# Tokens first in the DMA queue, layer 0 prepared in four chunks, query rows loaded instead of set, and a new order

**Trace summary.** How to read it: one execution, slowest core, us unless ns; L and a number is a source line. 1 busy time by engine, 2 the same in 40 slices (tenths; PEclk the granted TensorE clock), 3 DMA queues, 4 the chain that set the end, 5 groups by cost and what they waited for, 6 DMA issues and landing times.

```text
span 557.6 us, 11952 instructions; the slowest of 8 cores (546.2 to 557.6 us)
## 1 busy us (share of the span) xinstructions
PE 468.3 (84%) x4808; PEld 250.7 (45%) x4808; DVE 390.9 (70%) x694; ACT 364.8 (65%) x553; POOL 154.1 (28%) x397
## 2 busy tenths in 40 slices
PE   0686859979999998699979988898899998988766
PEld 0564426634664564264312222344344555755545
DVE  7327947596699339967588997989886768387033
ACT  1336446855958874389866675878779886866721
POOL 3646412244315324312200000123221355122210
PEclk9998959988999999699979897999898998898969
DMA  6156963002200052500410000000170400300000
GB/s 90 32 139 176 206 78 57 3 1 74 46 1 4 2 114 41 109 5 2 94 21 4 2 2 1 2 4 1 44 131 2 87 3 22 67 4 11 3 1 9
DMA packets 37519, 23.68 MB, mean 42 GB/s; under 512 B 5992, under 2 KB 35928, under 8 KB 37464
## 3 DMA queue, kind: packets, MB, share of 16 engines
q1 hardware_dynamic: 37464, 22.92, 20.5%
HBM read 13.58 MB, written 8.91 MB: 40 GB/s over the span
## 4 chain that ended last, share of the span: by engine, by line
PE 54%; DVE 22%; ACT 10%; issue 6%; DMA 4%; POOL 4%; SPq 0%; POOLq 0%; DVEq 0%; ACTq 0%
DVE NM L1270 17%; PE PS L998 17%; PE PS L1099 9%; PE PS L976 7%; ACT EXPS L1133 6%; PE PS L948 6%; PE PS L1109 4%; PE PS L921 4%; DMA KS<-scratch_parts 2%; PE PS L1021 2%; PE PS L1029 1%; PE PS L964 1%; DMA scratch_parts<-PARTS 1%; PE PS L1041 1%; ACT L1133 1%
## 5 line engine op out<-in xcount | busy, mean ns | idle before, releaser
L1270 DVE TENSOR_REDUCE NM<-PS 128x2 f32<-128x1024 f32 (+1 forms) x248 | 283.0, 1182 | 54.1 <-PE PS L948 27.3
L1133 ACT ACTIVATE EXPS<-PS 128x1024 f32<-128x1024 f32 (+1 forms) x280 | 238.4, 905 | 76.5 <-PE PS L976 74.9
L998 PE MATMUL PS<-EXPS,V 128*32 128x256 f32 (+2 forms) x1984 | 135.2, 391 | 1.5 <-POOL EXPS L1524 1.4
L976 PE MATMUL PS<-QS,KS 64*128 64x256 bf16 (+2 forms) x992 | 105.7, 286 | 24.3 <-ACT EXPS L1133 12.4
L948 PE MATMUL PS<-KS,QS 64*128 64x512 bf16 (+3 forms) x544 | 99.7, 384 | 19.3 <-DVE NM L1270 7.5
L976 PEld LDWEIGHTS PS<-QS,KS 64*128 64x128 bf16 x992 | 34.0, 96 | 99.2 <-ACT EXPS L1133 34.7
L998 PEld LDWEIGHTS PS<-EXPS,V 128*32 128x32 f32 x1984 | 52.1, 112 | 43.2 <-issue 25.1
L1540 POOL CAST CT<-NM 128x8 bf16<-128x8 f32 (+2 forms) x44 | 8.4, 191 | 200.1 <-DVE NM L1284 102.8
L1099 PE MATMUL PS<-HID,W 128*128 128x256 f32 x228 | 56.4, 405 | 0.0
L948 PEld LDWEIGHTS PS<-KS,QS 64*128 64x128 bf16 x544 | 26.6, 97 | 63.5 <-DVE NM L1270 24.2
L1099 PEld LDWEIGHTS PS<-HID,W 128*128 128x128 f32 x228 | 45.2, 203 | 9.2 <-ACT HID L1118 1.3
(11 more groups left out here) (126 smaller groups left out, 460.0 us busy)
## 6 DMA issues: line engine op xcount, KB each, us to landing
KS<-scratch_parts SPq DMA_DIRECT2D x16, 192.0 KB, 4.1
scratch_parts<-PARTS SPq DMA_DIRECT2D x15, 192.0 KB, 2.1
QS<-scratch_parts SPq DMA_DIRECT2D x14, 192.0 KB, 4.4
scratch_parts<-PARTS SPq DMA_DIRECT2D x18, 128.0 KB, 2.0
KS<-scratch_parts SPq DMA_DIRECT2D x4, 384.0 KB, 9.3
scratch_parts<-PARTS SPq DMA_DIRECT2D x3, 384.0 KB, 5.5
scratch_parts<-PARTS SPq DMA_DIRECT2D x17, 64.0 KB, 1.7
KS<-key_rows SPq DMA_DIRECT2D x4, 256.0 KB, 7.8
```

The source lines that it names most:

```text
L976: last = pe.matmul(ring_bank(s, BANK, e)[:, i * n * P:(i + 1) * n * P], KS[at, par, 2 * g + q, kt * P:(kt + 1) * P], QS[at, par, 2 * g + q ...
L998: last = pe.matmul(to[32 * j:32 * j + 32, (lo - a0) * P:na * P], V[:, l % 2, kt, VW * h:VW * h + 32], exps(l, u, g, kt)[:, j, :], start=(k ...
L1133: act.activation(planes, both_banks(of, many * w).rearrange("p e (q n) -> p e q n", q=many), ACT.Exp)\
L1270: dve.tensor_reduce(least, both_banks(of, many * n).rearrange("p e (q n) -> p e q n", q=many), AXX, ALU.max, negate=True).then_inc(sm["v_r ...
```

**Old kernel.**

| | us |
|---|---|
| median of 3 runs | 559.56 |
| the profiled execution | 559.31 |
| its span on core 6, the slowest | 557.6 |
| PE busy / DVE busy / ACT busy | 468.3 / 390.9 / 364.8 |

**Task.**

```python
x = x + 0.5 * ffn(layernorm(x))          # layer 0
x = x + attn(layernorm(x))               # layer 1: 16 heads of 8, ALiBi bias, no mask
x = x + 0.5 * ffn(layernorm(x))          # layer 2, same weights as layer 0

def ffn(x):
    h = rms(x, n1_w)
    q, k, v = rms(h @ wq.T, qn_w), rms(h @ wk.T, kn_w), h @ wv.T     # per head
    a = softmax(where(causal, q @ k.T * 8 ** -0.5, -inf)) @ v @ wo.T
    x = x + a (features 0 to 31 set to zero)
    y = rms(x, n2_w); w = top 2 of softmax(y @ gate_w.T), normalized
    moe = sum over four experts of w[e] * expert[e](y)               # gelu and silu MLPs
    return x + moe (features 0 to 31 set to zero)
```

**Modification.**

- Layer 0 is prepared in four chunks of two tiles instead of two, two and four.
- The step clear is gone. Two loads rows00 and rows01 (256 KB each) bring the extra query rows from DRAM, with zeros in them. The row of shares moved to another place of query_rows.
- The first loads are put in a fixed order (FIRST).
- p_rstd of layer 0 may only run behind the p_split of chunk 0 or 1 on POOL.
- plan() takes the time of a transfer from its bytes, 165 KB per us, and lets small ones (turn, m_x) pass beside the large.
- plan() takes EVEN off a max or score step for each such step whose PSUM banks are still held. RELUCTANCE, CUT_RELUCTANCE and URGENCY have other values.

```diff
-PREP = {0: [(0, 2), (2, 2), (4, 4)], 1: DONE[0], 2: DONE[1]}
+PREP = {0: [(0, 2), (2, 2), (4, 2), (6, 2)], 1: DONE[0], 2: DONE[1]}
...
-LOADS = ["x0", "vectors", "w_early", "heads"] + [f"x{c}" for c in range(1, len(PREP[0]))] + \
-        ["keys00", "keys01", "shares"] + LATE
+FIRST = ["x0", "vectors", "w_early", "x1", "heads", "x2", "x3"] + [f"{k}0{e}" for k in ("keys", "rows") for e in range(2)] + ["shares"]
+LOADS = FIRST + LATE
...
-URGENCY = {('clear',): 2154.7, ('diag', 0): 3812.4, ('diag', 2): 1516.7, ('draw',): 531.1, ('evac', 0): -1721.9,
+URGENCY = {('diag', 0): 4495.4, ('diag', 2): 733.9, ('draw',): -795.2, ('evac', 0): -2184.8, ('evac', 1): -1786.2,
...
-RELUCTANCE = 604.66
+RELUCTANCE = 904.94
...
-CUT_RELUCTANCE = 329.49
+CUT_RELUCTANCE = 462.31
+
+EVEN = 821.27
...
+KB_US = 165.0
+SMALL = ("turn", "m_x")
+LANDING_US = 1.8
...
-    step(("clear",), ("v", 8.8, []))
...
-            step(("p_rstd", l, c), ("g", 0.63 + 0.16 * n, [("g", ("p_stats", l, c))]))
+            later = [("g", ("p_split", 0, min(c, 1), w, 3)) for w in range(2)] if l == 0 else []
+            step(("p_rstd", l, c), ("g", 0.63 + 0.16 * n, [("g", ("p_stats", l, c))] + later))
...
-            if (l, w) == (0, 0):
-                free.append(("v", ("clear",)))
...
+    for n, name in enumerate(FIRST):
+        way["d", ("load", name)] = 1e6 - 1e3 * n
...
-            op = max(can, key=lambda o: way[o] - shy * changes[o])
+            op = max(can, key=lambda o: way[o] - shy * changes[o] - (EVEN * held.get(o[1][0], 0) if e == "t" else 0.0))
...
                         for e in range(2):
                             pe_waits.wait_ge(f"d_keys{par}{e}", sm, 16)
-                            if l == 1:
-                                pe_waits.wait_ge(f"d_rows{par}{e}", sm, 16)
-                        pe_waits.wait_ge("v_clear", sm, 1)
+                            pe_waits.wait_ge(f"d_rows{par}{e}", sm, 16)
...
-                    elif s[0] == "clear":
-
-                        for e in range(2):
-                            rows = QS[HROWS * e + 32:HROWS * (e + 1), 0, :, :].rearrange("p m t -> p (m t)").bitcast(FP32)
-                            last = dve.memset(rows, 0.0)
-                        last.then_inc(sm["v_clear"], 1)
```

More of the change, by code:

```diff
@@ L98, in additive_rows @@
             query[1, ALIBI_ROW + 2 * n + 1, h] = part
-    query[0, 0, 0, 0:2 * T] = np.stack([tiles % 2 == 0, tiles % 2 == 1], axis=1).reshape(-1)
+    query[LAYERS, 0, 0, 0:2 * T] = np.stack([tiles % 2 == 0, tiles % 2 == 1], axis=1).reshape(-1)
     for p, tile in enumerate(tiles):
@@ L346 @@
 TABLES = {"score": ("exp",), "m_rexp": ("exp",), "rescale": ("exp",), "tanh": ("exp", "gelu"), "gelu": ("gelu",), "p_root": ("sqrt",)}
 TABLE_US = 1.28
-RELUCTANCE = 604.66
+RELUCTANCE = 904.94
 CUT = {"max": "rows", "score": "rows", "values": "columns", "turn": "columns"}
 CUT_US = 0.1
-CUT_RELUCTANCE = 329.49
+CUT_RELUCTANCE = 462.31
+EVEN = 821.27
 STRETCH_US, COOL, WARM = 3.413, 0.41, 0.76
-TRANSFER = {("load", "x0"): 0.8, ("load", "x1"): 0.8, ("load", "x2"): 1.5, ("load", "vectors"): 0.1, ("load", "heads"): 0.1, ("load", "shares"): 0.1,
-            ("load", "w_early"): 1.4, ("load", "w_up"): 2.5, ("load", "w_mid"): 2.8, ("load", "w_down"): 2.2, ("load", "w_attn"): 1.3,
-            ("load",): 1.7, ("p_store",): 0.8, ("stack",): 2.6, ("turn",): 0.3, ("rows2",): 3.4, ("m_x",): 0.5}
@@ L365, with transfer_us @@
                            "m_yturn", "m_gate", "m_up", "m_down")
+def transfer_us(name):
+    kind = name[0]
+    if kind == "load":
+        what = name[1]
+        if what in WEIGHTS:
+            at = weight_columns(what)
+            return (at.stop - at.start) * P * 4 / 1024 / KB_US
+        if what[0] == "x":
+            return PREP[0][int(what[1:])][1] * P * D * 4 / 1024 / KB_US
+        return NEXTRA * H // 2 * S * 2 / 1024 / KB_US if what[:4] in ("keys", "rows") else 0.1
+    if kind in ("p_store", "stack"):
+        n = made(*name[1:4])[1] * P * P * 2 / 1024
+        return n * (SLOTS if kind == "stack" else STORES[name[3]][name[4]][1]) / KB_US
+    return {"turn": 0.1, "rows2": 2 * NEXTRA * H // 2 * S * 2 / 1024 / KB_US, "m_x": 0.5}[kind]
 def table_of(op):
@@ L416, in all_steps @@
             ps = [("d", ("stack",) + x) for x in stacks_for(s)]
-            ps += [("d", ("load", f"{k}{l % 2}{e}")) for e in range(2) for k in ("keys", "rows") if l == 1 or k == "keys"]
-            ps += [("g", ("draw",)), ("v", ("clear",))]
+            ps += [("d", ("load", f"{k}{l % 2}{e}")) for e in range(2) for k in ("keys", "rows") if l < 2 or k == "keys"]
+            ps.append(("g", ("draw",)))
             if l == 2:
@@ L584, in plan @@
             emptied[name] = [("s", ("evac",) + name[1:4])]
-    def transfer(name):
-        return TRANSFER.get(name[:2], TRANSFER.get(name[:1]))
     def length(op):
         if op[0] == "d":
-            return ops[op][0] + transfer(op[1]) + LANDING_US
+            return ops[op][0] + transfer_us(op[1]) + LANDING_US
         return ops[op][0] + SIGNAL[op[0]]
@@ L673, in plan @@
             ready[e].remove(op)
+            if e == "t" and op[1][0] in held:
+                held[op[1][0]] += 1
             if e == "t" and op[1] in emptied:
@@ L686, in plan @@
             if e == "d":
-                moving = max(moving, free_at[e]) + transfer(op[1])
-                ends = moving + LANDING_US
+                if op[1][0] in SMALL:
+                    ends = free_at[e] + transfer_us(op[1]) + LANDING_US
+                else:
+                    moving = max(moving, free_at[e]) + transfer_us(op[1])
+                    ends = moving + LANDING_US
             running += [(ends, op), (free_at[e], None)]
@@ L697, in plan @@
         banks += empties.get(op, [])
+        if op in empties and op[1][0] in held:
+            held[op[1][0]] -= 1
         for u in waiting[op]:
@@ L1643, in _ @@
                                                            query_rows[int(n[-2])].rearrange("r (m e) t -> e r m t", e=2)[int(n[-1])])
[L1644 removed]
+                               for par in range(2) for e in range(2)},
                             **{k: lambda n: (x_tiles[:, halves_of[n]], x_source[:, halves_of[n]]) for k in halves_of}}[s[1]](s[1])
```

60 lines of the change are left out of this document (29 added, 31 removed).

**Predicted.** No engine is full over the span; stages were bound by a transfer, PE or DVE in turn. From 559.3: -3.8 - 6.2 + 0.5 - 3.7 + 1.0 + 4 = 551.1 us, range 542 to 561.

**Outcome.** Faster: a run takes 2.4% less time than it did.

The changed kernel takes 545.86 us (median of 4 runs, 542.6 to 547.18) where the kernel before takes 559.49 beside it: a ratio of 0.9757, 95% interval 0.9721 to 0.9793, so 2.4% faster. The forecast was 551.1 with a range of 542 to 561.

What follows compares the result with a forecast made beforehand.

Steps and rivals of the forecast that it cites:

- Start, -3.8: Up to the first max product: first product with weights 5.0 us earlier, 1.2 lost on late tokens; bounds -7.8 and -1.
- the rest of the way is as long as now: From p_sum to the first max product: gains and losses cancel, so the length stays the same.
- The DMA stretch, -6.2: From 60 to 80 us: PE's 6.2 us wait for the stack of k goes whole; bounds -7 and 0.
- the fourth chunk at +0.5: Nine more ACT activations and two table loads, where ACT has slack; cost 0.5 us, bounds 0 and 5.
- the wait only moves: Rival: small turn transfers or later chunks wait behind w_mid and w_down, 6.2 us stay, 557.3; chance 0.17.
- Layer 0 behind it, -3.7 + 1.0: Rest of layer 0: three fewer reduces where DVE bounds, -3.7 us; six more table loads among the experts, +1.0.
- tables on the path: Rival: added table loads stand before work PE awaits, costing 7.7 and 2.6 us; 559.9, no change; chance 0.12.
- Layer 1, +4: Up to the last score of 1.1: 7.6 us gained, 11.9 lost to nine later max steps; bounds 0 and 14.4.
- a stretch some 7 us shorter: Sign: experts to the last score of unit 1.0 take some 7 us less, or the prediction falls.
- starved DVE: Rival: ACT holds the bunched scores, twelve max steps come late, costing 19.0 us instead of 4; 566.1, chance 0.12.
- Layer 2 and the end, 0: Later units of layer 1, layer 2 and the end keep work and nearly the order: 0, bounds -3 and 3.
- more than I count: Rival: layer 1 costs nothing and no table load lies on the path; 545.6 us, chance 0.17.

Runs made afterwards that it cites:

- three_chunks: The changed kernel with tiles 4 to 7 prepared as one chunk, the steps of chunk 3 left out of every list; ratio 0.9884 to the kernel before.
- start_two: The kernel before with the start alone changed, all tokens ahead of the extra rows, both squares first on POOL; 551.1 us, ratio 0.9864.
- the mixed kernels: One kernel's lists up to layer 0's last m_yturn, the other's behind: changed then old 0.9741, old then changed 0.9984, against the kernel before.
- kernels with the new tail: The changed kernel (0.9757), and the kernel before with the changed lists behind m_yturn of layer 0's last chunk (0.9984).

**Why the prediction held, and which steps missed.**

**Start, -3.8.** The first product was foretold at 9.8 and came at 9.68, the first max at 34 to 36 and came at 35.22: -3.5 between the profiled cores, -2.1 in the medians. The two steps between were both wrong. I took the last tokens in the queue for those of x3 and placed the wait on POOL, p_sum at 15.9: they were those of x2, the wait fell on DVE (3.97), and p_sum came at 14.50. And "the rest of the way is as long as now" missed: 19.1 became 20.7 (17.4 became 20.9 in the medians); by three_chunks up to 1.7 of it is the fourth chunk. start_two shows 7.6 to be had from the start alone.

**The DMA stretch, -6.2, with the fourth chunk at +0.5.** Right in kind: no wait for KS<-scratch_parts, and the chunks are worth 7.1 at the end where the two terms make 5.7. The term that was mis-sized is the stretch as a whole: from the first max to m_yturn 1 the kernel takes 95.0 instead of 106.4, so 11.4 less. This is where the forecast lost most of its 5.2 us to the result. The waits of PE in this stretch, summed and as medians over the cores, show what the term had wrong. Those for a DMA fell from 7.6 to 4.3, so by 3.3 and not by 6.2: my rival that the wait only moves was partly so (2.3 to 5.0 for QS<-CTS). Those for DVE fell from 5.9 to 1.9, which no term of mine had. The two largest waits for DVE before (core 6, 39 to 145 us), then after (core 0, 35 to 131 us):

```profile
PE PS L976 <- DVE NM L1270: 2.0, 4, 0.6
PE PS L948 <- DVE NM L1270: 1.5, 4, 0.7
```

```profile
PE PS L970 <- DVE NM L1286: 1.2, 4, 0.5
PE PS L986 <- DVE NM L1286: 0.6, 1, 0.6
```

And PE was busy for 84.0 us instead of 86.4, at a granted clock of 0.94 instead of 0.89. In three_chunks, which keeps the lists of after, the waits for a DMA are 9.3 and those for DVE 2.6. So the fourth chunk goes with the shorter waits for a DMA and the new order with those for DVE. In length three_chunks puts 8.5 of the 11.4 on the chunks and 2.9 on the order, each within the scatter of 3 named above.

**Layer 0 behind it, -3.7 + 1.0.** From m_yturn 1 to m_yturn 3: 95.3 before, 92.5 after, -2.8 against -2.7. The sum came out and its second term is false, so the agreement is luck: a load costs 1.28, not a sixth of 1.0. If the six loads cost their full length, as twelve more did, that is 7.7, and by this estimate the denser order gave some 10, not 3.7; that half was not measured by itself. The rival "tables on the path" had the price right and the result wrong, as it left out what the loads buy.

**Layer 1, +4.** 3.1 in the medians, 3 to 5 with the mixed kernels. The total is near and its parts are not, so this is luck too. From m_yturn 3 to the last exponential of unit 1.0 51.6 became 46.9: 4.7 gained where 7.6 was foretold (48.6 to 41), and my sign of a stretch some 7 us shorter did not come. I had PE as the bound there. The rows of core 0 show ACT, first its timeline, then two stretches:

```profile
255.26 15.51 ACT L1155 ACTIVATE EXPS<-PS 128x1024 f32<-128x1024 f32 x17
```

```profile
252.00:270.00 18.00, 13.84 (x96) 3.14 (x96) 2.45 (x2) 17.95 (x25) 2.64 (x4) 0.98 0.41 89
270.00:290.00 20.00, 15.63 (x86) 4.38 (x84) 19.44 (x27) 6.17 (x11) 1.71 (x8) 0.76 0.01 2
```

While the bunched scores pass, ACT runs 17 exponentials back to back; it is busy for 17.95 of 18 us and DVE for 2.45; behind them DVE is busy 19.44 of 20 with the max steps left over and ACT 6.17. From there to the last exponential of 1.1 46.5 became 55.7 (foretold +11.9, measured +9.2). Behind it come 5.6 more and 7.0 less in units 1.2 and 1.3, which I had at nothing. The rival of the starved DVE was right that ACT holds the scores, but its condition was not met: it was to decide from 46 us on, counted from 242 us, which is 1.9 behind m_yturn 3, to the start of PE's last score. The same count is 43.2 in after. Its price fell, with 9.2 lost behind the scores where it had 19.

**Layer 2 and the end, 0.** -2.8, inside the bounds of 3 that I gave it. Both kernels with the new tail have it, 2.4 to 3.1; which step gives it stays open.

The rival "more than I count", 545.6, met the number and not the reasons: it wanted a layer 1 that costs nothing and no load on the path.

**What to carry to other kernels.**

When PE or ACT idles in front of a transfer, count what must have passed by then: a fourth chunk, with stacks half as large, moved the end by 7.1 us, another order of the same bytes by 2.2. An engine that is busy for a quarter of the time can still set the pace by the order of its list: look at what stands between two operations that someone waits for. Before taking table loads out, ask which exponential waits meanwhile; here 2.6 us of loads bought an exponential in time that was worth, by estimate, 7.7 (2.6 and the 5.1 lost without them). And look at which engine is full while steps of one kind are bunched: the scores of unit 1.0, with no max between them, went no faster than ACT's exponentials.
